# A fused graph convolution and gated recurrence: convolution pieces on TensorE moved behind the gate products

### Which function is being tuned?

```python
def reference(x, adj, ...):                      # x, adj: 64 x 128 x 128
    # L0: five group convolutions on nodes 0..24 (two GCN layers each, 128->256->128)
    for g, idx in enumerate(GROUPS):             # 25, 9, 7, 6 and 6 nodes
        h = graph_conv(x[:, idx], adj[:, idx][:, :, idx], W1[g], b1[g])
        out = graph_conv(h, adj[:, idx][:, :, idx], W2[g], b2[g])
        fused[:, idx] += softmax(fusion_w)[g] * out
    x = layernorm(x + fused)
    # L1: five GRU steps
    A = (adj != 0)
    h = x
    for l in range(5):
        agg = einsum('bij,bid->bjd', A, h @ weight[l])
        h = gru_cell(agg, h, w_ih, w_hh, b_ih, b_hh)   # r, z: sigmoid; n: tanh(i_n + r*h_n)
    return layernorm(x + h * mask)
```

### What was edited?

On TensorE, a step's convolution piece moves from between the products with the state and the transpose to behind the products with the neighbour sums, ahead of the aggregation. ScalarE and VectorE evacuate it behind the tanh and behind the update of the state, ahead of the evacuations of the aggregation. The plan spreads the pieces and the normalizations otherwise over the steps. The additions of the small groups (gather) and the making of the 0/1 adjacency (ones) for chunks 1 to 3 move from VectorE to GpSimd. In the opening, the addition to x is split so that visit 0 comes first, evacuations of later layers' weights move behind the convolution, and visits 1 to 3 are normalized later and partly on GpSimd.

```diff
 class Plan:
-    ADJ, Y, HA, HB, SA, SB, OUT, GATHER, BACK = 2, 3, 4, 5, 6, 7, 8, 9, 10
-    STATS1 = {11 + 2 * j + h: (j, h) for j in range(SLOTS) for h in range(2)}
+    ADJ, Y, HA, HB, SA, SB, OA, OB, GATHER, BACK, FIRST, REST = 2, 3, 4, 5, 6, 7, 8, 9, 10, 10, 11, (12, 13)
+    ONES = {5: 0, 6: 1, 7: 2, 8: 3}
+    STATS1 = {14: 0, 15: 1, 16: 2, 17: 3}
...
# TensorE, in each step; the products with the state stand above
-                c = next_chunk(w)
-                if c is not None:
-                    if w.i == Plan.ADJ:
-                        pe.wait_ge(hi_ok, k + 2)
-                        adjacency(c)
...
-                    if w.i == Plan.BACK:
-                        back(c)
                 if w.out:
...
                     turn(PT, ...)
...
                 product(PR, wl_now, 0, xhi, xlo, False, True).then_inc(r_ps, 1)
                 if k:
                     pe.wait_ge(c_ok, k)
                 product(PI, wl_now, 2, xhi, xlo, True, True).then_inc(i_ps, 1)
                 product(PZ, wl_now, 1, xhi, xlo, False, True).then_inc(z_ps, 1)
+                c = next_chunk(w)
+                if c is not None:
+                    if w.i == Plan.ADJ:
...
+                        adjacency(c)
...
+                    if w.i == Plan.SA:
+                        second_a(c)
+                        second_b1(c)
+                    if w.i == Plan.SB:
+                        second_b2(c)
+                    if w.i == Plan.OA:
+                        output_a(c)
+                    if w.i == Plan.OB:
+                        output_b(c)
+                    if w.i == Plan.BACK:
+                        back(c)
                 if w.feed:
...
                         aggregate(k + 2, ...)
...
# ScalarE, in each step, behind the tanh
-                if w.feed:
-                    aggregated(k + 2)
-                if w.turn == "step":
-                    act.wait_ge(h_ok, k)
-                    nc.scalar.copy(hhi[:, w.prev, :], hT[:, w.prev, :]).then_inc(hi_ok, 1)
                 c = next_chunk(w)
                 if c is not None:
                     if w.i == Plan.ADJ:
                         adjacency(c)
...
+                if w.feed:
+                    aggregated(k + 2, PG)
...
+                if w.turn == "step":
+                    act.wait_ge(h_ok, k)
+                    nc.scalar.copy(hhi[:, w.prev, :], hT[:, w.prev, :]).then_inc(hi_ok, 1)
...
# VectorE, in each step, behind the update of the state
                 if w.turn:
                     end_step(k, w.prev)
-                if w.enter is not None:
-                    lo_state(k + 2)
-                if w.feed:
-                    lo_neighbours(k + 2)
-                if w.turn == "step":
-                    lo_state(k + 3)
...
                     if w.i == Plan.HB:
                         hidden_b0(c)
...
-                    if w.i == Plan.GATHER:
-                        gather(c)
...
+                if w.feed:
+                    lo_neighbours(k + 2, PG)
+                if w.turn == "step":
+                    lo_state(k + 3)
...
# GpSimd, in each step
             for w in ALL_WINDOWS:
+                c = next_chunk(w)
+                if c is not None and w.i == Plan.GATHER:
+                    gather(c)
                 pool.wait_ge(n_ok, w.k + 1)
                 nc.gpsimd.tensor_tensor(dg[:, w.k % 2, :], hT[:, w.slot, :], ng[:, w.k % 2, :], ALU.subtract).then_inc(d_ok, 1)
...
+                if c is not None and w.i in Plan.ONES:
+                    ones(c * SLOTS + Plan.ONES[w.i])
...
# VectorE, opening
             gather(0)
             scaled(1)
-            add(0)
-            for visit in range(SLOTS):
-                norm1(visit)
+            low_weights(2)
+            add(0, True)
+            norm1(0)
+            add(0, False)
+            half_norm1(0, HALVES[1])
+            norm1(1)
+            low_weights(3)
+            low_weights(4)
```

More of the change, by code:

```diff
@@ L269, in build, with gather_part @@
         ADDS = n_runs(TB)
+        SP_ADJ, ACT_ADJ, POOL_ADJ = TB[0:2] + TB[3:4] + TA[0:1], TB[2:3] + TB[4:5] + TA[1:2], TA[2:4]
         XT_SP, XT_POOL = range(0, NT - 2), range(NT - 2, NT)
+        def gather_part(t, i, v, n):
+            g, k, b0 = TILES[t]
+            into = fused[:].rearrange("p (b n) -> p b n", n=NP)[:, b0:b0 + k, v:v + n]
+            return into, part[:, OFF[t] + i * k:OFF[t] + (i + n) * k].rearrange("p (n k) -> p k n", k=k)
         @block.sync
@@ L352, in spread, with ones, gather, norm1 @@
                             ksel[k][0:r, :].unsqueeze(1).unsqueeze(1).to_broadcast([r, a, n, k]), ALU.mult)
-                last.then_inc(bd_ok, 1)
+                last.then_inc(bdb_ok, 1)
+            def ones(visit):
+                pool.wait_ge(xa_in, 64 * (visit // SLOTS) + 64)
+                ab = an[:, visit * SB:(visit + 1) * SB, :]
+                nc.gpsimd.tensor_scalar(ab, ab, 0.0, 0.0, ALU.is_equal, ALU.is_equal).then_inc(a_ok, 1)
+            def gather(c):
+                n_add = 0
+                pool.wait_ge(oa_ok, c + 1)
+                for t in TB:
+                    g, k, b0 = TILES[t]
+                    pool.wait_ge(ob_ok, (NG - 1) * c + g)
+                    for i, v, n in runs(GROUPS[g]):
+                        if n_add:
+                            pool.wait_ge(gathered, ADDS * c + n_add)
+                        n_add += 1
+                        into, these = gather_part(t, i, v, n)
+                        nc.gpsimd.tensor_tensor(into, into, these, ALU.add).then_inc(gathered, 1)
+            def norm1(visit):
+                o = visit % SLOTS
+                pool.wait_ge(ln1_rs, visit + 1)
+                for q in EVERY:
+                    xq = xn[:, visit * SB + q, :]
+                    last = nc.gpsimd.tensor_scalar(xq, xq, rs1[:, o, q:q + 1], nm1[:, o, q:q + 1], ALU.mult, ALU.add)
+                last.then_inc(ln1_pool, 1)
             def deviation(ag, rs, nm, done, visit):
@@ L382, in _ @@
             for visit in range(SLOTS):
+                ones(visit)
+            deviation1(0)
+            deviation1(1)
+            for visit in (2, 3):
                 deviation1(visit)
+                norm1(visit)
             for w in ALL_WINDOWS:
+                c = next_chunk(w)
+                if c is not None and w.i == Plan.GATHER:
+                    gather(c)
                 pool.wait_ge(n_ok, w.k + 1)
                 nc.gpsimd.tensor_tensor(dg[:, w.k % 2, :], hT[:, w.slot, :], ng[:, w.k % 2, :], ALU.subtract).then_inc(d_ok, 1)
[L388 to L392, removed]
+                if stats1(w) is not None:
+                    deviation1(stats1(w))
+                if stats2(w) is not None:
+                    deviation2(stats2(w))
+                if c is not None and w.i in Plan.ONES:
+                    ones(c * SLOTS + Plan.ONES[w.i])
                 if w.sg + 2 < CHUNKS and w.i == Plan.DEGREES:
@@ L422, in _, with high_weights @@
             nc.scalar.copy(wlt[:, 4, :], P[3][:, 0:128]).then_inc(wlt_ok, 1)
-            for l in range(LAYERS):
+            def high_weights(l):
                 act.wait_ge(prep_f, l + 1)
@@ L469, in output @@
                     a, b = group_cols(g)
-                    last = nc.scalar.activation(part[:, a:b], banks(c)["o"][1][:, a:b], ACT.Relu, bias=fb2[:, g:g + 1], scale=fw[:, g:g + 1])
-                last.then_inc(ob_ok, 1)
+                    nc.scalar.activation(part[:, a:b], banks(c)["o"][1][:, a:b], ACT.Relu, bias=fb2[:, g:g + 1],
+                                         scale=fw[:, g:g + 1]).then_inc(ob_ok, 1)
             def norm1(visit, some=EVERY):
@@ L480, in norm1 @@
                     last = nc.scalar.activation(xq, xq, ACT.Identity, bias=nm1[:, o, q:q + 1], scale=rs1[:, o, q:q + 1])
-                if SB - 1 in some:
+                if SB - 1 in some or visit == 0:
                     last.then_inc(ln1_ok, 1)
@@ L505, in _, with high_state, state, aggregated @@
             second_a(0)
+            high_weights(1)
+            nc.scalar.activation(fmx[:], fmx[:], ACT.Sigmoid)
             act.wait_ge(b_ok, 1)
-            output(0)
-            def begin(visit, bank):
+            output_a(0)
+            output_b(0)
+            for l in range(2, LAYERS):
+                high_weights(l)
+            def high_state(visit, bank):
                 act.wait_ge(X_ps, visit + 1)
-                nc.scalar.copy(hT[:, visit % SLOTS, :], bank[:])
                 nc.scalar.copy(hhi[:, visit % SLOTS, :], bank[:]).then_inc(hi_ok, 1)
-            def aggregated(m):
-                act.wait_ge(G_ps, m + 1)
-                nc.scalar.copy(ghi[:, m % SLOTS, :], PG[:]).then_inc(ghi_ok, 1)
-            norm1(0)
-            norm1(1)
[L522 to L527, removed]
+            def state(visit, bank):
+                if visit < SLOTS:
+                    act.wait_ge(lo_ok, visit + 1)
+                else:
+                    act.wait_ge(X_ps, visit + 1)
```

(211 more changed lines are left out.)

153 lines of the change are left out of this document (73 added, 80 removed).

### What does the profiler show before the change?

The page is one execution under the profiler, slowest core; times in us unless marked ns, Lnnn a source line. Parts: engine busy times, 40 slices in busy tenths (PEclk is TensorE's granted clock), DMA queues, the critical chain, the costliest instruction groups (busy, mean ns, idle before and its releaser), DMA issues.

```text
span 614.2 us, 8294 instructions
## 1 busy us (share of the span) xinstructions
PE 536.9 (87%) x2907; PEld 446.0 (73%) x2907; DVE 440.7 (72%) x976; ACT 372.2 (61%) x691; POOL 211.4 (34%) x258
## 2 busy tenths in 40 slices
PE   3929988879999988897998998887999999999981
PEld 2827767758888777776787876776778888888860
DVE  4575755558989954657996975546888897878775
ACT  2438544446777554473786655536588677677754
POOL 7161212112653221311664323121345323424325
PEclk9959998979999988988998998999999999999995
DMA  5756500000000000000000000000000000000002
GB/s 150 176 156 164 130 20 1 1 1 0 2 1 1 1 28 18 0 19 1 17 1 19 0 1 2 17 2 18 1 18 0 19 1 13 6 18 18 1 18 68
DMA packets 35566, 17.27 MB, mean 28 GB/s; under 512 B 4273, under 2 KB 35502, under 8 KB 35526
## 3 DMA queue, kind: packets, MB, share of 16 engines
q1 hardware_dynamic: 33152, 15.78, 9.9%
q10 hardware_dynamic: 1926, 0.79, 0.5%
q0 software_dynamic: 448, 0.19, 0.2%
HBM read 12.54 MB, written 4.19 MB: 27 GB/s over the span
## 4 chain that ended last, share of the span: by engine, by line
PE 50%; DVE 27%; ACT 12%; POOL 6%; issue 3%; ACTq 1%; DVEq 0%; POOLq 0%
PE p L949 10%; PE p L951 10%; PE p L950 10%; PE p L936 6%; PE p L943 5%; DVE cg L770 4%; DVE cg L773 4%; DVE hT L737 4%; DVE dg L735 3%; PE p L883 3%; ACT rg L535 3%; DVE hlo L724 3%; POOL rs L360 2%; POOL dg L387 2%; DVE xn L671 2%
## 5 line engine op out<-in xcount | busy, mean ns | idle before, releaser
L387 POOL TENSOR_TENSOR dg<-hT,ng 128x512 f32<-128x512 f32 x80 | 122.1, 1527 | 368.1 <-ACT ng L545 368.1
L770 DVE SCALAR_TENSOR_TENSOR cg<-p,biasc,rg 128x512 f32<-128x512 f32 x80 | 59.9, 749 | 119.3 <-ACT rg L535 119.0
L949 PE MATMUL p<-hhi,wh 128*128 128x512 f32 x240 | 102.8, 428 | 4.0 <-ACT zg L543 3.6
L949 PE MATMUL p<-ghi,wf 128*128 128x512 f32 x240 | 106.3, 443 | 0.0
L950 PE MATMUL p<-glo,wf 128*128 128x512 f32 x240 | 98.1, 409 | 0.0
L951 PE MATMUL p<-ghi,wf 128*128 128x512 f32 x240 | 97.7, 407 | 0.0
L533 ACT COPY nat<-p 128x512 f32<-128x512 f32 x64 | 37.6, 588 | 97.2 <-PE p L936 96.6
L950 PE MATMUL p<-hlo,wh 128*128 128x512 f32 x240 | 94.9, 395 | 0.0
L951 PE MATMUL p<-hhi,wh 128*128 128x512 f32 x240 | 94.9, 395 | 0.0
L535 ACT ACTIVATE rg<-p,gb 128x512 f32<-128x512 f32 x80 | 55.1, 689 | 39.6 <-PE p L951 33.6
L724 DVE TENSOR_TENSOR hlo<-hT,hhi 128x512 fp32r<-128x512 f32 x80 | 70.0, 875 | 5.6 <-ACT hhi L513 4.6
(11 more groups left out here) (122 smaller groups left out, 828.6 us busy)
## 6 DMA issues: line engine op xcount, KB each, us to landing
xn<-in_x_dram SPq DMA_DIRECT2D x8, 512.0 KB, 5.2
an<-in_adj_dram SPq DMA_DIRECT2D x8, 512.0 KB, 7.1
out_dram<-xn SPq DMA_DIRECT2D x16, 256.0 KB, 2.3
w<-in_L_gnn_W_dram SPq DMA_DIRECT2D x2, 640.0 KB, 5.5
xt<-in_x_dram SPq DMA_DIRECT2D x16, 50.0 KB
zg<-in_L_gnn_weight_dram ACTq DMA_DIRECT2D x1, 320.0 KB, 4.3
xt<-in_x_dram SPq DMA_DIRECT2D x8, 36.0 KB
xt<-in_x_dram SPq DMA_DIRECT2D x12, 24.0 KB
```

The source lines that it names most:

```text
L387: nc.gpsimd.tensor_tensor(dg[:, w.k % 2, :], hT[:, w.slot, :], ng[:, w.k % 2, :], ALU.subtract).then_inc(d_ok, 1)
L770: STT(cg[:, p, :], PH[:], bhn, rg[:, p, :], ALU.add, ALU.mult).then_inc(t1_ok, 1)
L949: MM(bank[:], w[:, 0, cols], xhi, start=start, stop=False)
```

### What were the times without the change?

| | |
|---|---|
| median of 3 runs | 617.41 us (614.87 to 617.59) |
| the profiled execution | 616.46 us, span 614.2 us |
| TensorE matmul busy | 536.9 us (87%) |
| VectorE busy | 440.7 us (72%) |
| ScalarE busy | 372.2 us (61%) |
| GpSimd busy | 211.4 us (34%) |
| mean granted TensorE clock | 0.946 |
| chain that ended last | TensorE 50%, VectorE 27%, ScalarE 12%, GpSimd 6% |

### What did the forecast say?

The prediction took TensorE to bound the steps, with a floor of 547 us. From 617.4 us it took 30 (stalls), 12 (clock), 5 (opening) and 8 (VectorE, remaining waits), about 562, and said 560 us, range 548 to 580 us.

### Did it help?

The edit saved 7.2% of the run time.

The changed kernel takes 570.76 us (median of 4 runs, 569.36 to 572.26), the kernel before, with one run more on this chip, 616.14 us (610.16 to 617.59). The ratio is 0.928, 95% interval 0.921 to 0.935: faster.

What follows compares the result with a forecast made beforehand.

Steps and rivals of the forecast that it cites:

- The stalls: TensorE's waits in the steps on evacuations before mid-step pieces: 35 us estimated, 30 us of them expected gone.
- The clock: TensorE's granted clock, which falls behind a wait: priced at 10 to 15 us over the span, 12 us expected gone.
- A term that was nearly not there: In the steps, VectorE's mid-step work no longer delays the state; with the remaining waits, 8 us less.
- The step that failed: the opening: Before the first step: visit 0's addition first, weight evacuations off the chain, second aggregation waits; 5 us less.
- The sum: Whole kernel: 617.4 - 30 - 12 - 5 - 8, about 562 us, said as 560 us.
- alone caused the 11.7 us: Gather and ones on VectorE, taken as sole cause of TensorE's longest listed wait, 11.7 us; both leave VectorE.
- The way to slower: GpSimd's gather and waiting evacuations delay later work; 27 piece steps slip 2.5 us each, 625 us; slower 0.03.

### Why was the prediction right in direction and about 10 us low?

The prediction was 560 us; it measured 570.76.

**The main cause.** The kernel got faster because TensorE no longer stands idle in front of its convolution pieces. A piece reads what VectorE evacuates last in a step. In the old order TensorE got there right behind its 9 products with the state, 1.9 us too early for the second-layer piece, and could not go on with anything else. Behind the 9 products with the neighbour sums it gets there 1.6 us after the evacuation's end, even with the evacuation still last in its step. With that move alone, and nothing else of the change, the kernel took 567.8 us against 614.3 us, and its steps 504.1 us against 553.0 us. With everything else but the move it took 588.9 us.

**The stalls: right, slightly small.** The prediction put TensorE's stalls at 35 us and foresaw 30 us of them gone. TensorE's idle time in the steps fell from 43.1 to 10.5 us, 32.6 us. Its estimate of the steps without stalls and at full clock, 442 us and 44 us for the pieces, was sound: TensorE was busy for 492.1 us in them, at a granted clock of 0.99.

**The clock: right, undersized.** The prediction took 12 us for the clock that falls behind a wait. TensorE's busy time in the steps fell by 17.8 us, from 509.9 to 492.1 us, as the mean granted clock in them rose from 0.96 to 0.99. What the clock has of it is an estimate of 14 to 17 us: 553.0 us at 0.96 lose 22 us and 502.6 us at 0.99 lose 5 us, and by the whole executions 614.2 us at 0.946 lose 33.2 us and 569.4 us at 0.967 lose 18.8 us. So a rise that looks small on the page is more than a quarter of the gain here. After a wait of 2.04 us the second-layer matmuls took 3.60 us for 16, at a granted clock of 0.52, and 1.91 us for the same 16 without the wait, at 1.00: these are the two levels, 1.2 and 2.4 GHz. Not every such wait is followed at once by the lower level: in the other two chunks of the kernel before, the same 16 matmuls took 2.40 us after 2.04 us of idleness, the clock falling only in their midst, and 1.96 us at a granted clock of 1.00 after 2.06 us. By the Trainium skill's page "TensorE: Matmul & The Clock Gate", Part 1 (What's actually happening), the monitor of TensorE's activity grants one of two levels, 1.2 or 2.4 GHz. The trace agrees: in the changed kernel the gate products start every 0.43 us at the beginning of the first step and every 0.23 us at its end.

**A term that was nearly not there.** The prediction took off 8 us more, for VectorE's work leaving mid-step and for remaining waits. The steps' gain was 50.4 us in all. The idle and busy time above fill it, and with the move alone, all of VectorE's work left where it was, it was 48.9 us already. So this term was worth 1.5 us net. The rest of the change did remove 5.8 us of waits before the transpose and before the products with the state (8.3 us with the move alone, 2.5 us in the full change), and gave back 3.4 us of waiting for the gather, the additions of the small groups (3.1 and 6.5 us). The earlier evacuation has no part in it: with the evacuations back at the end of the step the kernel took 571.4 us, no different. The three terms together, 30 + 12 + 8 = 50 us, fit the steps' 50.4 us, but only because the third made up for the other two. That is luck.

**The step that failed: the opening.** The prediction took 5 us off, since the addition to x starts with visit 0. It read VectorE's and ScalarE's new order and passed over GpSimd's. The making of the 0/1 adjacency (ones) moved from VectorE to GpSimd for chunk 0 too, and not for chunks 1 to 3 alone. On GpSimd its four operations take 7.6 us in a row and stand ahead of the first deviation, a step of the normalization that was released at 41.9 us and started at 49.1 us. The first step started at 54.5 us, where it had been 49.0 us: 5.5 us later instead of 5 us earlier. With only that order changed (one deviation, one ones operation, in turn) it started at 45.3 us in the fastest run, 3.7 us earlier than before the change, and the kernel took 565.1 us in the median. So the reordering of the addition was worth 3.7 us of the 5 us at most, and ones in front cost 6.6 to 6.9 us in the profiles, by two other kernels with the changed kernel's opening, whose first steps started at 51.9 and 52.2 us (5 to 7 us by the medians). The remaining 2.3 to 2.6 us of the 54.5 us are those of one execution: TensorE's matmuls of chunk 0's convolution ran at little more than half the rate from 21 to 26 us, 2.93 us for a product that took 1.53 us before the change and 1.54 us with the same opening in another kernel.

**The size of the miss.** The sum came to 562.4 us and was rounded down to 560 us. The measured 570.76 us are 8.4 us above the sum, and the opening, 8 to 10.5 us longer than forecast, is all of it.

**Wrong on gather.** Gather adds the outputs of the small groups, and TensorE's piece "back" needs it. The prediction said that the place of gather and ones on VectorE "alone caused the 11.7 us" of waiting before "back". With both left on VectorE and only the piece moved, that wait was 3.1 us, so the piece's place made most of it. In the full change, with gather on GpSimd, it is 6.5 us, and with gather on GpSimd and the piece in its old place 16.1 us. Two things made it longer: GpSimd takes 4.46 us for the eight additions, where VectorE took 2.17 us, and the new plan spreads the output piece over two steps, so that gather stands in the same step as "back" and no longer one step ahead. How much each of the two costs was not run apart.

**The way to slower** priced a slip of 2.5 us in each of 27 piece steps. It did not come. Its 625 us fit that slip on top of the forecast time (560 us and 67 us), and not on top of the gain, as it was worded. GpSimd's gather did hold up its own subtraction, by 0.7 us in the chunk shown in the last section (ready at 257.7 us, started at 258.4 us). But the idle time left on TensorE is mostly another one: 6.5 of 10.5 us are "back" waiting for the gather itself.

### What carries over to other kernels?

Where an engine in program order waits for an evacuation, look first for independent work of its own that can stand ahead of the wait: one block moved gave 46 us of 614 here, and no other engine had to become faster. Two remedies for one stall don't add (in the steps 33 us and 49 us gave 50 us), so price them together, not one by one. When one edit of a large change can be timed alone, time it: here all the rest added nothing to it, 570.8 us against 567.8 us. When work moves to an idle engine, read what stands behind it in that engine's order: GpSimd, busy for 34% of the span before the change, still had one place, ahead of the first step, where 7.6 us of new work delayed everything.

### What did the runs show of the hardware?

GpSimd took longer than VectorE for the work that moved to it. The 0/1 test of the adjacency took it 1.93 us for 128x512 elements, 7.6 us for four such blocks, where VectorE did the same 128x2048 elements in 1.2 to 1.7 us, in another form of the comparison. VectorE's eight additions of the gather took 2.17 us and GpSimd's 4.46 us, and 3.80 us with the piece in its old place. Timelines of VectorE in the kernel before, and of GpSimd in the changed one:

```profile
277.20 2.17 DVE L663 TENSOR_TENSOR fused<-fused,part 128x72 f32<-128x72 f32 x8
```

```profile
252.75 1.04 POOL L398 TENSOR_TENSOR rs<-rs,minus_half 128x4 f32<-128x4 f32 x1
...
254.01 4.46 POOL L382 TENSOR_TENSOR fused<-fused,part 128x72 f32<-128x72 f32 x8
258.43 1.26 POOL L433 TENSOR_TENSOR dg<-hT,ng 128x512 f32<-128x512 f32 x1
```

The Trainium skill's page "GPSIMD Engine Reference", section 4.1 (Engine selection), has GpSimd about 2 times slower than VectorE for elementwise work with two inputs, and roughly at line rate with one input. The gather agrees with the first (4.46 to 2.17 us). The ones operation has one input and, in GpSimd's form, two comparisons with constants, and is 4 to 6 times slower; here the measurement decides. The last timeline also shows the gather starting late: a deviation of 1.04 us (L398) stands ahead of it on GpSimd, while the last of the gather's input was ready at 251.9 us. So the changed plan put two of GpSimd's slow jobs in a row ahead of TensorE's "back", which TensorE reached at 255.5 us.
